# Row sums of the second attention taken from a column of ones, and the scale moved into VectorE's residual

### What is the reference?

```python
x = x + _L0_xattn_ref(_layernorm(x), ctx_1024, ...)          # stage A: attention to 64 keys with features and W_qv
x = x + _L0_ffn_ref(_layernorm(x), ...)                      # stage B: 64 small units of 16 hidden values
x = x + _L1_xattn_ref(_layernorm(x), ctx_1024, ctx_1024, WQ, WK, WV)   # stage C: the second attention
x = x + _L1_ffn_ref(_layernorm(x), ...)                      # stage D/E: 128 -> 512, gelu, layernorm, -> 128

def _L1_xattn_ref(query, key, value, WQ, WK, WV):
    q, k, v = query @ WQ.T, key @ WK.T, value @ WV.T
    scores = jnp.einsum('bqh,bkh->bqk', q, k) / sqrt(H)
    attn = jax.nn.softmax(scores, axis=2)
    return jnp.einsum('bqk,bkh->bqh', attn, v)
```

### What was edited?

The values of stage C get a 129th column of ones, so the output matmul gives each token's row sum beside its unnormalised output. The exponentials no longer accumulate a sum, GpSimd's multiplication of the weights goes, the transposes take the exponentials directly, and VectorE takes the reciprocal of the sums from PSUM and applies it tile by tile in the residual. The output in PSUM is laid out in two banks of two tiles of 129 columns. Beside this the order of the steps in all five queues is new; no step besides those named is added or dropped.

```diff
-        oC_ps = ps[:, KC * 512 + 256:KE * 512 + 256]
+        oC_ps = ps[:, KC * 512:KC * 512 + 1024].rearrange("p (b n) -> p b n", b=2)[:, :, 0:258].rearrange("p b (t n) -> p b t n", t=2)
...
-        values = sb("values", [P, NG * P])
+        values = sb("values", [P, NG, P + 1])
...
+                pool.memset(values[:, :, P:P + 1], 1.0).then_inc(S0["one_col"], 1)
...
-            normalise(C, pC, rsC, aC, 0)
...
             def exps_C(g):
                 act.wait_ge(C["sh"], g + 1)
-                need(act, C["a"], g - 1)
+                need(act, C["aT_mm"], g - 1)
...
-                                          bias=shC[:, g, q:q + 1], scale=nC["rstd"][:, g, k:k + 1], accum_out=smC[:, g, q:q + 1])
+                                          bias=shC[:, g, q:q + 1], scale=nC["rstd"][:, g, k:k + 1])
...
+            def row_scale_C(g):
+                dve.wait_ge(C["out_mm"], g + 1)
+                dve.reciprocal(rsC[:, g, :].rearrange("p (b t) -> p b t", b=2), oC_ps[:, :, :, P]).then_inc(C["rs"], 1)
...
             def residual_C(g):
-                dve.wait_ge(C["out_mm"], g + 1)
-                dve.tensor_tensor(xg(g), oC_ps, xg(g), ALU.add).then_inc(C["x"], 1)
+                dve.wait_ge(C["rs"], g + 1)
+                for k in range(GT):
+                    last = dve.scalar_tensor_tensor(xtile(g, k), oC_ps[:, k // 2, k % 2, 0:P], rsC[:, g, k:k + 1], xtile(g, k), ALU.mult, ALU.add)
+                last.then_inc(C["x"], 1)
...
             def aT(ch, a, dst, g):
-                pe.wait_ge(ch["a"], g + 1)
+                pe.wait_ge(ch["a"] if ch is A else ch["p"], g + 1)
...
             def outC(g):
+                if g == 0:
+                    pe.wait_ge(S0["one_col"], HC + 1)
...
-                        last = pe.matmul(oC_ps[:, k * P:(k + 1) * P], aTC[g % 2][rows, t * P:(t + 1) * P], values[rows, g * P:(g + 1) * P],
+                        last = pe.matmul(oC_ps[:, b, t, :], aTC[g % 2][rows, t * P:(t + 1) * P], values[rows, g, :],
```

An example of the new order, from VectorE's queue:

```diff
-            row_scale(C, smC, rsC, 4)
-            stats(B, nB, 7)
-            aggregate(B, nB, 7)
-            sum_of_down_weights()
-            centre_down_weights()
+            square(0, 2)
+            residual_B(5)
+            add_squares_01(0)
+            square(0, 3)
+            stats(C, nC, 5)
+            row_scale_C(4)
+            residual_C(4)
```

More of the change, by code:

```diff
@@ L431, in _ @@
-            normalise(A, pA, rsA, aA, 5)
-            add_bout(2)
-            rstd(B, nB, 4)
+            add_bout(2)
+            rstd(B, nB, 3)
+            rstd(C, nC, 0)
+            normalise(A, pA, rsA, aA, 5)
+            rstd(B, nB, 4)
+            rstd(A, nA, 7)
             add_bout(3)
             rstd(C, nC, 1)
-            normalise(C, pC, rsC, aC, 1)
+            weights_below(0)
             rstd(Dd, nD, 0)
-            weights_below(0)
+            normalise(A, pA, rsA, aA, 6)
@@ L439, in _ @@
             weights_below(1)
-            normalise(A, pA, rsA, aA, 6)
+            rstd(B, nB, 5)
             add_bout(4)
+            high_half(0)
+            normalise(A, pA, rsA, aA, 7)
             rstd(C, nC, 2)
-            rstd(B, nB, 5)
-            normalise(C, pC, rsC, aC, 2)
-            high_half(0)
+            add_bout(5)
+            rstd(B, nB, 6)
+            rstd(C, nC, 3)
             rstd(Dd, nD, 1)
-            add_bout(5)
-            rstd(C, nC, 3)
-            rstd(B, nB, 6)
@@ L450, in _ @@
[L450 to L456, removed]
             add_bout(6)
             rstd(B, nB, 7)
+            rstd(Dd, nD, 2)
+            rstd(C, nC, 4)
+            high_half(1)
+            add_out_bias(0)
+            add_squares_23(0)
+            add_bout(7)
+            rstd(C, nC, 5)
+            high_half(2)
@@ L459, in _ @@
             rstd(Dd, nD, 3)
-            add_bout(7)
-            add_out_bias(0)
-            rstd(C, nC, 5)
             rstd(Dd, nD, 4)
-            add_squares_23(0)
-            normalise(C, pC, rsC, aC, 5)
+            rstd_hidden(0)
+            add_out_bias(1)
+            high_half(3)
+            add_out_bias(2)
             rstd(C, nC, 6)
-            high_half(3)
-            rstd_hidden(0)
-            normalise(C, pC, rsC, aC, 6)
+            add_squares_23(1)
             high_half(4)
+            rstd(C, nC, 7)
@@ L535, in key_values @@
                 act.wait_ge(S0["val_mm"], half + 1)
-                act.activation(values[:, half * 512:(half + 1) * 512], bank((KC, KE)[half]), ACT.Copy).then_inc(S0["val"], 1)
+                act.activation(values[:, half * 4:(half + 1) * 4, 0:P], bank((KC, KE)[half]).rearrange("p (g n) -> p g n", g=4), ACT.Copy).then_inc(S0["val"], 1)
             def evac_xT(ch, src, dst, g):
@@ L616, in _ @@
             evac_xT(A, xTA_ps(1), xTA, 1)
+            batch_exps(0)
             keys_by_w2(1)
-            batch_exps(0)
+            projected_keys(0)
+            similarity_keys(1)
             evac_aT(A, aTA_ps(0), aTA, 0)
-            projected_keys(0)
+            weight_sums()
             exps_A(1)
-            weight_sums()
+            evac_xT(A, xTA_ps(2), xTA, 2)
             batch_exps(1)
-            similarity_keys(1)
-            evac_xT(A, xTA_ps(2), xTA, 2)
+            projected_keys(1)
@@ L662, in _ @@
-            unit_inputs(2)
-            evac_xT(A, xTA_ps(5), xTA, 5)
+            units(1, 6)
+            exps_A(5)
+            units(1, 7)
             exps_C(0)
[L665 to L668, removed]
+            batch_exps(5)
+            evac_xT(B, xTB_ps, xTB, 3)
             units(2, 0)
@@ L682, in _ @@
             units(2, 7)
-            evac_aT(A, aTA_ps(5), aTA, 5)
-            exps_C(1)
+            exps_A(6)
             unit_sums(2)
             units(3, 0)
-            exps_A(6)
+            units(3, 1)
+            evac_xT(C, xTC_ps, xTC, 1)
             evac_xT(B, xTB_ps, xTB, 4)
-            units(3, 1)
-            evac_aT(C, aTC_ps, aTC, 1)
+            batch_exps(6)
             units(3, 2)
             units(3, 3)
-            batch_exps(6)
             units(3, 4)
+            exps_C(1)
+            evac_aT(A, aTA_ps(6), aTA, 6)
+            evac_xT(A, xTA_ps(7), xTA, 7)
             unit_inputs(4)
-            evac_xT(C, xTC_ps, xTC, 2)
+            evac_aT(C, aTC_ps, aTC, 1)
             units(3, 5)
@@ L707, in _ @@
             units(4, 3)
+            batch_exps(7)
+            units(4, 4)
+            exps_C(2)
+            unit_inputs(5)
+            evac_aT(A, aTA_ps(7), aTA, 7)
+            units(4, 5)
             evac_aT(C, aTC_ps, aTC, 2)
-            units(4, 4)
-            units(4, 5)
-            evac_xT(A, xTA_ps(7), xTA, 7)
             units(4, 6)
-            unit_inputs(5)
-            evac_xT(C, xTC_ps, xTC, 3)
             units(4, 7)
-            exps_A(7)
-            exps_C(3)
-            batch_exps(7)
+            fold_norm_weight()
             unit_sums(4)
@@ L729, in _ @@
             units(5, 6)
+            evac_xT(B, xTB_ps, xTB, 6)
+            exps_C(3)
+            units(5, 7)
+            out_bias_row()
+            evac_aT(C, aTC_ps, aTC, 3)
+            gelu(0, 0)
+            unit_inputs(6)
+            unit_sums(5)
+            gelu(0, 1)
+            evac_xT(B, xTB_ps, xTB, 7)
             evac_xT(C, xTC_ps, xTC, 4)
-            units(5, 7)
-            unit_inputs(6)
-            fold_norm_weight()
+            gelu(0, 2)
+            gelu(0, 3)
             exps_C(4)
-            gelu(0, 0)
+            unit_inputs(7)
@@ L768, in _ @@
-            gelu(1, 0)
-            evac_aT(C, aTC_ps, aTC, 6)
             gelu(1, 1)
             gelu(1, 2)
+            units(7, 7)
             gelu(1, 3)
+            evac_xT(C, xTC_ps, xTC, 6)
             gelu(2, 0)
-            evac_xT(C, xTC_ps, xTC, 7)
+            unit_sums(7)
+            exps_C(6)
+            square(2, 0)
+            evac_aT(C, aTC_ps, aTC, 6)
             gelu(2, 1)
             gelu(2, 2)
+            square(2, 1)
+            gelu(2, 3)
+            evac_xT(C, xTC_ps, xTC, 7)
@@ L1096, in _ @@
             tile_max(0)
+            tile_max_diagonal(0)
+            batch_max(0)
+            row_scale(A, smA, rsA, 0)
+            batch_shift(0)
             stats(A, nA, 2)
-            row_scale(A, smA, rsA, 0)
-            tile_max_diagonal(0)
             stats(A, nA, 3)
-            batch_max(0)
-            batch_shift(0)
+            batch_sum(0)
+            batch_scale(0)
+            batch_mean(0)
             aggregate(A, nA, 2)
+            fold_mean(0)
             key_term(1)
@@ L1105, in _ @@
             row_max_A(1)
-            key_outputs(1)
-            batch_sum(0)
-            tile_max(1)
-            batch_scale(0)
-            batch_mean(0)
-            tile_max_diagonal(1)
-            fold_mean(0)
-            product(0)
-            row_scale(A, smA, rsA, 1)
+            product(0)
+            tile_max(1)
+            norm(A, nA, xnA, 2)
+            tile_max_diagonal(1)
+            row_scale(A, smA, rsA, 1)
```

(353 more changed lines are left out.)

365 lines of the change are left out of this document (130 added, 235 removed).

### What did one profiled run look like?

How to read it: one execution, slowest core, us unless ns; L and a number is a source line. 1 busy time by engine, 2 the same in 40 slices (tenths; PEclk the granted TensorE clock), 3 DMA queues, 4 the chain that set the end, 5 groups by cost and what they waited for, 6 DMA issues and landing times.

```text
span 179.1 us, 4360 instructions
## 1 busy us (share of the span) xinstructions
PE 167.0 (93%) x1339; PEld 126.9 (71%) x1339; DVE 150.5 (84%) x621; ACT 141.1 (79%) x342; POOL 101.0 (56%) x136
## 2 busy tenths in 40 slices
PE   6979998998999999999899997997899999999992
PEld 5749887785689686869558665396348787767792
DVE  1689999997798998998888987869899997948784
ACT  0647661679897999998999999999989987966700
POOL 2224261573055482987335457484585898798492
PEclk9999999999999999999999999999999999999999
DMA  4995000242005013031081160070013214531113
GB/s 148 303 388 180 0 0 0 58 114 70 4 0 117 0 34 91 2 89 32 0 149 32 32 144 2 7 173 2 4 33 98 45 57 90 94 62 59 59 62 120
DMA packets 16839, 13.21 MB, mean 74 GB/s; under 512 B 9520, under 2 KB 13744, under 8 KB 16816
## 3 DMA queue, kind: packets, MB, share of 16 engines
q1 hardware_dynamic: 16672, 12.92, 28.0%
q10 hardware_dynamic: 144, 0.02, 0.1%
HBM read 4.54 MB, written 2.10 MB: 37 GB/s over the span
## 4 chain that ended last, share of the span: by engine, by line
PE 42%; ACT 22%; DVE 12%; issue 10%; DMA 5%; SPq 4%; POOL 3%; DVEq 0%; ACTq 0%; POOLq 0%
ACT u L584 12%; PE ps L1681 12%; DMA spread<-sB 5%; PE ps L1448 4%; SPq L278 4%; PE ps L1633 3%; PE ps L1634 3%; PE ps L1530 2%; PE ps L1600 2%; PE ps L1537 2%; ACT pC L559 2%; PE ps L1510 2%; PE ps L1511 2%; ACT pA L549 1%; POOL rsE L386 1%
## 5 line engine op out<-in xcount | busy, mean ns | idle before, releaser
L584 ACT ACTIVATE u<-spread,b_s,cols 128x512 f32<-128x512 f32 x64 | 48.7, 808 | 1.7 <-DMA spread<-sB 1.7
L1681 PEld LDWEIGHTS ps<-wc,gel 128*128 128x128 f32 x256 | 30.5, 191 | 1.6 <-issue 0.6
L1681 PE MATMUL ps<-wc,gel 128*128 128x129 f32 x256 | 31.5, 275 | 0.0
L596 ACT ACTIVATE gel<-ps 128x512 f32<-128x512 f32 x32 | 18.3, 595 | 2.9 <-PE ps L1634 1.5
L1530 PE MATMUL ps<-u,pack 128*32 128x512 f32 x128 | 16.4, 602 | 1.1 <-ACT u L584 0.9
L364 POOL TENSOR_TENSOR aA<-pA,rsA 128x256 f32<-128x256 f32 x8 | 5.0, 624 | 21.2 <-DVE rsA L885 21.2
L601 ACT ACTIVATE sq<-gel 128x512 f32<-128x512 f32 x24 | 14.3, 629 | 1.7 <-PE ps L1642 1.6
L386 POOL TENSOR_TENSOR rsE<-vc,neg_half 128x4 f32<-128x4 f32 x8 | 9.9, 1236 | 6.2 <-DVE vc L1074 6.1
L549 ACT ACTIVATE pA<-simA,mxA 128x64 f32<-128x64 f32 x32 | 10.7, 343 | 3.1 <-DVE mxA L869 3.1
L1510 PE MATMUL ps<-w,xTA 128*128 128x128 f32 x64 | 12.8, 282 | 0.0
L1633 PE MATMUL ps<-turned,wfc_q 128*128 128x512 f16 x32 | 12.2, 382 | 0.6 <-DVE X L1082 0.5
(11 more groups left out here) (168 smaller groups left out, 466.6 us busy)
## 6 DMA issues: line engine op xcount, KB each, us to landing
spread<-sB SPq DMA_DIRECT2D x32, 128.0 KB, 2.4
X<-in_x SPq DMA_DIRECT2D x8, 256.0 KB, 6.6
out<-X SPq DMA_DIRECT2D x7, 256.0 KB, 2.2
cT<-in_ctxT SPq DMA_DIRECT2D x2, 256.0 KB, 4.6
CTX<-in_ctx SPq DMA_DIRECT2D x2, 256.0 KB, 6.0
pack<-in_pack SPq DMA_DIRECT2D x1, 384.0 KB, 6.3
wqv<-in_wqv SPq DMA_DIRECT2D x1, 256.0 KB, 5.3
wfc<-in_wfc SPq DMA_DIRECT2D x1, 256.0 KB, 6.1
```

The source lines that it names most:

```text
L584: act.activation(u[:, c, :], spread[g % 2][:, be, :], ACT.Relu, bias=b1_s[:, c:c + 1], scale=col(C_U1 + c)).then_inc(B["u"], 1)
L596: act.activation(gel[g % 2][:, c, :], bank((KP, KQ)[c % 2]), ACT.Gelu).then_inc(Dd["gel"], 1)
L1681: last = pe.matmul(o_pair[pair_of(g)][:, k // 2, k % 2, :], gel[g % 2][:, c, k * P:(k + 1) * P], wc[:, c, :], start=c == 0, stop=c == HC - ...
```

### How long did it take before?

| | |
|---|---|
| median of 3 runs | 180.6 us (179.99 to 180.93) |
| the profiled execution | 180.85 us, its span 179.1 us |
| TensorE matmul, busy | 167.0 us (93%) |
| VectorE | 150.5 us (84%) |
| ScalarE | 141.1 us (79%) |
| GpSimd | 101.0 us (56%) |

### Did it help?

The edit cost 0.63% of the run time.

The change made the kernel slightly slower: 181.72 us median of 20 runs (180.33 to 185.62) against 180.18 us of 20 runs before, ratio 1.0063 with a 95% interval of 1.0036 to 1.0089. The forecast was 179.0 us.

The account below looks back on a forecast made before the run. No engine alone bounds 80 to 140 us: ScalarE, TensorE and VectorE are all nearly full. ScalarE loses 5.8 us, VectorE gains 4.8, and 1 to 2.5 us is expected in time: 179.0 us, range 176.4 to 181.5.

Parts of the forecast that it names:

- The accumulator reads cost 0.83 us a group, and seven of the eight groups lie between 80 and 140 us: ScalarE, second attention: four dropped 207 ns reads a group save 6.6 us in all, about 5.8 us between 80 and 140.
- The new order can't be sized: All engine queues: reordering shifts waits by an unknown amount, which widens the range more than the terms do.
- The multiplication on GpSimd stands between exponentials and transposes: GpSimd, second attention: the 616 ns multiplication goes; GpSimd has slack, but its handover stands between those steps.
- The added column: Output matmuls of the second attention: the 129th column costs TensorE next to nothing.
- The longer residual costs VectorE 0.68 us a group: VectorE, second attention: four 343 ns passes replace one of 688 ns, adding 5.5 us in all, about 4.8 between 80 and 140.
- The maximum over the engines' busy time falls, so the time falls: Between 80 and 140 us: busiest engine falls from 57.97 to about 57.2 us, giving 1 to 2.5 us in time.
- The banks are held about 1 us longer: Second attention's PSUM banks: held about 1 us longer at the end, but released earlier from waiting for normalised weights.
- The strongest way to the other side: VectorE at 57.2 of 60 us: its longer residual delays the next group's transposes and statistics; half of 4.8 us lost, 182.5 us.

### Why was the prediction wrong?

The forecast was 1 to 2.5 us faster, and the kernel became 0.6% slower. Two steps failed. The forecast put TensorE's clock at nothing, and the clock makes most of the measured loss. And it took less work on ScalarE for less time: the work removed was about half of what it counted, and none of it shows in the time.

The main cause of the loss is TensorE's clock. In the new order the transposes of the exponentials stand right behind the exponentials, and TensorE works only 1.04 of the 3 us from 119 to 122 us (2.49 before). In 14 of 20 runs of the changed kernel the mean granted clock was 0.991 or less; in 38 recorded runs of the kernel before it was never under 0.997. The profiled execution of the change itself kept its clock. Two variants of it (Square in place of Exp in one group, and the residual as one unscaled pass) show the fall: the clock halves at about 122 us and is back by 126 us, which costs 1.7 us of full-speed work. Of the 15 runs that the ratio is of, nine had a mean clock near 0.99 and took 181.3 to 182.7 us, and six had full clock and took 180.3 to 181.2. By their means (181.36 us for the 15, 180.61 for the six, 180.23 for the kernel before), the clock makes about 0.75 of the 1.1 us of loss. With eight matmuls put into those waits, nine of ten runs kept the clock and the kernel took 180.58 us, ratio 1.0003 (0.9968 to 1.0038). On the same chip in the same session, the two variants without them kept it in three and in two of ten. The forecast asked nothing about what new idle time of TensorE would do to its clock; the profile before showed it at full level throughout.

The other question is why even the runs at full clock, with a median of 180.5 us, gained nothing. By the steps of the forecast:

- "The accumulator reads cost 0.83 us a group, and seven of the eight groups lie between 80 and 140 us." Mis-sized: four times the mean of 207 ns counts spans that overlap. Four exponentials took 1.66 us with the reads and 1.29 without, so 0.37 us a group, 3.0 us in all and not 6.6. And of the eight groups only six have their exponentials in that stretch and five their residual (before: 61.6, 75.2, 86.8, 98.3, 111.8, 122.2, 131.9 and 141.1 us), so it is 2.2 us there, not 5.8.
- "The new order can't be sized." One part could be: each change from Gelu to Exp and back is two table loads of 1.28 us, and the written order of ScalarE's queue shows them. The new order has two loads more, 2.6 us, which takes back nearly all of the 3.0 us: ScalarE's busy time in the whole span went from 141.1 to 140.6 us. Between 80 and 140 us it even rose from 57.97 to 59.03 us, with one load more there and with steps that the new order moved in.
- "The multiplication on GpSimd stands between exponentials and transposes." It went, but before, TensorE's matmuls hadn't waited for it between 100 and 144 us, and its weight loads 0.2 us only. The transposes, placed nearer, now wait 2.1 us for the exponentials themselves. The added column was rightly put at nothing: the output matmuls are busy 5.6 us in all, 5.7 before.
- "The longer residual costs VectorE 0.68 us a group." Mis-sized the same way: 8.9 - 5.5 = 3.4 us in all by busy time, 0.43 a group. That VectorE wouldn't become the bound was right for the new order: with the residual as one unscaled pass the kernel took 182.1 us, and at full clock 181.1 and 181.5, no better.
- "The maximum over the engines' busy time falls, so the time falls." This step failed as a rule, not only in its size. By its own terms the maximum fell by 57.97 - 57.2 = 0.8 us, and the forecast took 1 to 2.5 us from it. With two table loads fewer, and TensorE's clock held, ScalarE lost 2.5 us of work and the kernel took 180.63 us against 180.58; without the extra matmuls three runs at full clock came out 0.5 us lower. An engine can be busy for 98% of a stretch, as ScalarE is here, and give back little or none of what is taken from it.
- "The banks are held about 1 us longer." Named, but not priced: by the trace it is 0.65 us (1.34 against 0.69 us from reciprocal or pass to the end of the residual). It is the costliest part of the mechanism that the traces show: the same functions in the old order took 186.83 us (ratio 1.033), with 3.8 us of waits of the next group's transposes for the residual (0.5 before). The new order hides that wait entirely (0.0 us). It does so while TensorE waits 2.1 us for exponentials and 1.2 us for their evacuation between 100 and 144 us. TensorE's idle time from 80 to 140 us, which the forecast wanted to shorten from 4.05 us, became 60 - 54.75 = 5.25 us.

The strongest way to the other side was named as VectorE's residual delaying the next group. (Half of 4.8 us on top of 180.6 us is 183.0 us, not the 182.5 given.) That wait is what the old order shows, and it isn't what made the changed kernel slower. What sets the end at full clock wasn't isolated: two table loads are worth 0.5 us at the most, and the residual's length nothing.

### What carries over to other kernels?

Where TensorE is kept at full clock by dense work, look at each new wait for its clock and not only for its length: here the same waits went with 180.5 us where the clock held and 181.7 us where it fell, in some executions and not in others, so read the clock of many runs. Size a small instruction by the start-to-start distance or the busy column, not by its mean time times its count. Before a lighter engine is counted as time, ask whether taking work from it has ever moved the end. In a queue that mixes functions of different tables, count the switches of the new order, and when a scale moves behind a matmul, price how long its PSUM banks stay held.

### What was not expected of the hardware?

- The halved clock appeared behind 1.05 us of work in 3 us, with no idle stretch longer than 1.42 us. Of the same code, six of 20 executions kept their clock. Matmuls of ones that show 1.28 us in the longest wait and 0.83 us in a later one held it in nine of ten.
- Adding eight matmuls made the kernel about 1 us faster by its median (181.7 to 180.6 us, in different sessions; against the kernel before, 1.0063 to 1.0003).
- ScalarE's accumulator read shows 0.21 us but adds 0.09 us to an exponential of 64 columns.
- Consecutive residual passes of 128x128 show 341 ns each on VectorE but keep it busy 0.28 us each.
- A switch of tables took 1.29 us from the load's start to the next activation's (122.61, then 123.90 us), with no further gap. The Trainium skill (ScalarE: Activation LUTs, What ACT_TABLE_LOAD costs) adds a drain of about 1380 ns to each switch, which this trace doesn't show, and the measurement decides here.
